# A selective scan on one core: borrowed banks for two decays, carries as a leading column, and a moved skip term

## The chip, the core and the metric

The kernel runs on one core of a Trainium2 chip. The core has five engines with a queue each: TensorE (matrix products into PSUM), VectorE, ScalarE, GpSimd and SyncE, which here issues all DMAs. They meet only through semaphores. The metric is the time of one execution on the device in microseconds (us), the median of several runs.

## The reference

Three stages follow one another on 8 x 768 tokens of 256 values: a bidirectional state-space mixer (two layers, in each a pass over two orders of the tokens, forward and backward), an attention layer and a layer of eight experts. Only the mixer is touched. Its core, cut to what matters:

```python
def step(h, t):
    d_t, B_t, C_t, x_t = t
    dA = jnp.exp(d_t[..., None] * A)
    h = dA * h + (d_t * x_t)[..., None] * B_t[:, None, :]
    y = jnp.einsum('bds,bs->bd', h, C_t)
    return (h, y)
...
xz = x @ ip; xin, z = jnp.split(xz, 2, axis=-1)
xc = silu(conv(xin) + cb)            # four taps
dbl = xc @ xp                        # step, B, C
delta = softplus(dt @ dw + db)
y = _selective_scan(xc, delta, Bm, Cm, A, dpar)   # + xc * Dpar
return y * silu(z) @ op
```

There are 512 channels, 16 states per channel and sequences of 768 steps.

## The kernel before

The mixer is `mamba`. Layers and directions give 8 stages; a stage has 16 chunks, two halves of 384 steps for each of 8 batch rows. So there are 128 rounds, one per chunk. Channels lie on the 128 partitions in 4 blocks (`MC`), time along the free axis.

A round runs over the 16 states `s`. For each state
- SyncE brings the row of B to all partitions (`b_wide`), and GpSimd multiplies it by `du` into `dbx` (L540), one of three buffers;
- ScalarE makes the decays exp(A * delta), one per block, in turn into two PSUM banks `a_bank` (L884). Decay n = 4s + c waits until scan n - 2 is done;
- VectorE scans each block (L967, `tensor_tensor_scan`) into `hs`; after the first scan of state s it multiplies the states of s - 1 by C, which TensorE has spread over the partitions in `c_bank` (L567), into `hc` (L922);
- TensorE adds `hc` into `y_bank` with a product by the identity (L576), one state later.

The scan of half 0 starts from the constant 0.0. That of half 1 starts from the end of half 0: ScalarE saves the last column of `hs` in `carry` (L833), and the scan reads its start value there with a pointer.

Beside this main line the engines work, in fixed slots of the same 16 states, on the chunk that ended (output projection, norm, residual), on the next one (projection of step, B and C, softplus, z) and on the one after it (input projection, convolution). Dicts at the head of the file (`PE_X`, `ACT_X`, `PE_SKIP`, `POOL_SKIP`, ...) say which slot has which step. These steps share two PSUM banks, `prep_bank0` and `prep_bank1` (`bank_a`, `bank_b`). On ScalarE a slot's work stands between the decays of blocks 0 and 1.

In state 1 ScalarE visits another function table (`silu`, L730 to L736): load the table, silu of the next chunk's convolution, silu of this chunk's z, load the table of exp and log again. In state 1 VectorE also multiplies the ended chunk's sum by its gated z (`gate_y`, L928). The skip term xc * Dpar is a product with a diagonal matrix into `y_bank` (L586), two blocks each in states 3 and 4; the same states hold the step projections (L652), and 5 and 6 the output projection (L675). Names with `sem.at(period, n)` are counts within a chunk; `period` may be another chunk's.

Of the kernel before, what the change touches and what calls it, by code (L numbers as in the profile page):

```python
# [35 lines left out]
PE_SKIP, PE_LOW = {3: (0, 1), 4: (2, 3)}, 2  # L36
# [3 lines left out]
PE_X = {1: (0,), 7: (1,), 8: (2,), 9: (3,)}  # L40
# [3 lines left out]
ACT_SILU = 1  # L44
# [5 lines left out]
ACT_X = {2: (0,), 9: (1, 2), 10: (3,)}  # L50
# [7 lines left out]
POOL_TAPS, POOL_SKIP, POOL_ROWS = 3, 7, 11  # L58
# [100 lines left out]
def mamba(nc, X, ident, eps5, w):  # L159
    with ExitStack() as ctx:  # L160
# [39 lines left out]
        dbx = sb("dbx", [P, 3, MC, HALF])  # L200
        hs = sb("hs", [P, 2, MC, HALF])
# [17 lines left out]
        bank_a, bank_b = (bank(f"prep_bank{i}")[:, 0:HALF] for i in range(2))  # L219
# [45 lines left out]
        a_ready = sem("a_ready", DS * MC)  # L265
# [6 lines left out]
        carry_saved = sem("carry_saved", DS)  # L272
        close_full = sem("close_full", CLOSE)
# [11 lines left out]
        halo_zeroed = plain("halo_zeroed")  # L285
        passed = plain("waits_passed")
# [53 lines left out]
        def dbx_buffer(ch, s):  # L340
            return dbx[:, (s + ch.half) % 3]

# [104 lines left out]
        def _(pool):  # L447
# [85 lines left out]
            def round_(cur, nxt, nn, prv):  # L533
                g = cur.g
                pool.wait_ge(du_ready.sem, du_ready.at(g, 1))
                for s in range(DS):
                    pool.wait_ge(b_loaded[s % SLOTS].sem, b_loaded[s % SLOTS].at(g, 16 * (s // SLOTS + 1)))
                    states = s - 2 + (cur.half == 0 and s < 2)
                    pool.wait_ge(scan_done.sem, scan_done.at(g, MC * states))
                    nc.gpsimd.tensor_tensor(dbx_buffer(cur, s), du[:, cur.half], wide(b_wide[:, s % SLOTS, :]), ALU.mult  # L540
                                            ).then_inc(dbx_ready.sem, 1)
                    prepare(s, nxt)
                    if prv is not None:
                        close(s, prv)
                    if cur.first and s == POOL_ROWS:
                        centre_w_out(cur)
                    if nn.first and s == POOL_TAPS:
                        set_taps(nn)
                    if nxt.first and s == POOL_SKIP:
                        set_skip(nxt)  # L550
# [8 lines left out]
        def _(pe):  # L559
            pe.wait_ge(mean_w_set, 1)  # L560
            pe.wait_ge(pick_set, 1)

# [37 lines left out]
            def convolve(s, ch, nxt, prv):  # L600
                g = ch.g
                for m in PE_X.get(s, ()):
                    if m == 0:
# [4 lines left out]
                        pe.wait_ge(z_read.sem, z_read.at(g - 2, MC))  # L608
                        if prv is None:
                            pe.wait_ge(close_free.sem, close_free.at(g - 3, CLOSE))  # L610
# [24 lines left out]
            def prepare(s, ch, prv):  # L635
                g, back = ch.g, ch.back
                if s == PE_LOW:
                    pe.wait_ge(xc_ready.sem, xc_ready.at(g, 1))
                    pe.wait_ge(z_read.sem, z_read.at(g - 1, MC))
                    if prv is None:  # L640
                        pe.wait_ge(close_free.sem, close_free.at(g - 2, CLOSE))
                    for k in range(MC):
                        last = nc.tensor.matmul(LOWB[0:NLOW], w_low[:, back, k, :],
                                                xc[:, ch.half, k, :], start=(k == 0), stop=(k == MC - 1))
                    last.then_inc(low_made.sem, 1)
# [78 lines left out]
        def _(act):  # L724
            nc.scalar.preload_act_table_set("natural_log_exp_and_others")
            act.wait_ge(ln_halved, 2)
            act.wait_ge(halo_zeroed, 1)

# [101 lines left out]
            def save_carry(ch, s):  # L830
                if ch.half == 0:
                    act.wait_ge(scan_done.sem, scan_done.at(ch.g, MC * (s + 1)))
                    nc.scalar.copy(carry[:, s, :], hs[:, s % 2, :, HALF - 1]).then_inc(carry_saved.sem, 1)  # L833
# [41 lines left out]

            def round_(cur, nxt, nn, prv):
# [3 lines left out]
                for s in range(DS):  # L880
                    for c in range(MC):
                        n = s * MC + c
                        act.wait_ge(scan_done.sem, scan_done.at(g, n - 1))
                        nc.scalar.activation(a_bank[n % 2][:, 0:HALF], delta[:, cur.half, c, :], ACT.Exp,  # L884
                                             scale=decay[:, cur.back, c, s:s + 1]).then_inc(a_ready.sem, 1)
                        if c == 0:
                            if s == 0 and prv is not None:
                                for m in (2, 3):
                                    read_z(cur, m)
                            if s == 0 and nxt.first:  # L890
# [11 lines left out]
                        if c == 2:  # L902
                            if s > 0:
                                save_carry(cur, s - 1)
                            elif prv is not None:
                                save_carry(prv, DS - 1)

# [9 lines left out]
        def _(dve):  # L917
            def times_c(ch, s):
# [3 lines left out]
                nc.vector.tensor_tensor(hc[:, s % 2], hs[:, s % 2], wide(c_bank[:, 0:HALF]), ALU.mult  # L922
# [29 lines left out]
            def start(c0, c1):  # L952
                pass

            def round_(cur, nxt, nn, prv):
                g = cur.g
                for s in range(DS):
                    dve.wait_ge(dbx_ready.sem, dbx_ready.at(g, s + 1))
                    if cur.half == 1:
                        dve.wait_ge(carry_saved.sem, carry_saved.at(cur.batch, min(DS - 1 + s, DS)))  # L960
                    elif s > 1:
                        dve.wait_ge(carry_saved.sem, carry_saved.at(cur.batch, s - 1))
                    dve.wait_ge(cmul_done.sem, cmul_done.at(g, s - 1))
                    for c in range(MC):
                        n = s * MC + c
                        dve.wait_ge(a_ready.sem, a_ready.at(g, n + 1))
                        nc.vector.tensor_tensor_scan(hs[:, s % 2, c, :], a_bank[n % 2][:, 0:HALF],  # L967
                                                     dbx_buffer(cur, s)[:, c, :],
                                                     0.0 if cur.half == 0 else carry[:, s, c:c + 1],
# [575 lines left out]
```

## Time and profile before

| | |
|---|---|
| Median of 3 runs | 12995.7 us (12995.3 to 12997.5) |
| Profiled execution | 12998.2 us, span of its instructions 12996.4 us |
| TensorE busy | 11539.6 us, 89% |
| VectorE busy | 11536.7 us, 89% |
| GpSimd busy | 9307.9 us, 72% |
| ScalarE busy | 8316.4 us, 64% |

The span runs from the first to the last instruction. Busy shares are means over the whole program. The mixer fills about the first 11400 us; attention and experts, which the change leaves alone, the rest. PE in the rows is TensorE, DVE VectorE, ACT ScalarE and POOL GpSimd. An idle time in square brackets is what the engine stood before the row, and behind the arrow is what ended it.

### The profile page before, as it was taken

How to read it: one execution, taken by the hardware profiler on the slowest of the kernel's cores; microseconds unless marked ns; L12 is line 12 of the kernel's file. 1: busy time of each engine (PE TensorE's matmuls, PEld its weight loads, DVE VectorE, ACT ScalarE, POOL GpSimd, SP SyncE). 2: the span in 40 equal slices, each digit the busy share in tenths (PEclk: the TensorE clock that was granted, in tenths of full speed). 3: DMA queues.
4: the chain of work that ended last, by engine and by line, in shares of the span. 5: the costliest groups of instructions: out<-in, count | busy, mean ns of one | idle time of the engine just before them, and what ended most of it. 6: DMA issues, size and time to landing. Idle time of an engine off the chain costs nothing. (4 is left out here: it accounts for less than half of the span.)

```text
span 12996.4 us, 141620 instructions
## 1 busy us (share of the span) xinstructions
PE 11539.6 (89%) x31766; PEld 5736.5 (44%) x31766; DVE 11536.7 (89%) x11680; ACT 8316.4 (64%) x15110; POOL 9307.9 (72%) x3029
## 2 busy tenths in 40 slices
PE   7999899999999999989999999999998999966888
PEld 3444444444444444444444444444444444443666
DVE  6999999999999999999999999999999999944222
ACT  6676677777667677767666677776766777711222
POOL 5887888888888888887788788888878888800000
PEclk9999999999999999999999999999999999977999
DMA  1111111111111111111111111111111111100000
GB/s 56 42 42 41 49 43 47 46 44 50 40 42 42 50 46 44 47 44 45 41 42 42 49 46 44 47 50 42 42 42 48 44 47 46 46 1 13 6 6 7
DMA packets 407011, 524.28 MB, mean 40 GB/s; under 512 B 85408, under 2 KB 387392, under 8 KB 406224
## 3 DMA queue, kind: packets, MB, share of 16 engines
q1 hardware_dynamic: 406224, 515.88, 13.5%
q8 instruction: 238, 3.90, 0.1%
q14 instruction: 549, 4.50, 0.1%
HBM read 468.51 MB, written 47.21 MB: 40 GB/s over the span
## 5 line engine op out<-in xcount | busy, mean ns | idle before, releaser
L540 POOL TENSOR_TENSOR dbx<-du,b_wide 128x1536 f32<-128x1536 f32 x2048 | 7055.1, 3452 | 1963.3 <-DVE hs L967 1958.0
L884 ACT ACTIVATE a_bank<-delta,decay 128x384 f32<-128x384 f32 x8192 | 4641.3, 583 | 3193.1 <-DVE hs L967 3178.7
L576 PE MATMUL y_bank<-hc,ident 128*128 128x512 f32 x12288 | 5830.1, 611 | 0.7 <-DVE hc L922 0.7
L967 DVE TENSOR_TENSOR_SCAN hs<-a_bank,carry,dbx 128x384 f32<-128x384 f32 x4096 | 3847.3, 1006 | 109.0 <-ACT a_bank L884 109.0
L967 DVE TENSOR_TENSOR_SCAN hs<-a_bank,dbx 128x384 f32<-128x384 f32 x4096 | 3594.1, 939 | 227.5 <-ACT a_bank L884 211.8
L922 DVE TENSOR_TENSOR hc<-hs,c_bank 128x1536 f32<-128x1536 f32 x2048 | 3555.8, 1736 | 33.3 <-PE c_bank L567 32.9
L576 PEld LDWEIGHTS y_bank<-hc,ident 128*128 128x128 f32 x12288 | 2341.0, 196 | 2335.4 <-issue 2307.3
L596 PE MATMUL prep_bank<-X,w_in 128*128 128x384 f32 x4144 | 1488.1, 492 | 36.8 <-ACT xin L748 15.2
L631 PE MATMUL prep_bank<-xin,tap_diag 128*128 128x384 f32 x3120 | 1129.8, 498 | 258.5 <-ACT prep_bank L775 250.4
L567 PE MATMUL c_bank<-bc_parts,pick 112*128 112x384 bf16 x2048 | 683.6, 334 | 742.4 <-DVE hc L922 736.9
L596 PEld LDWEIGHTS prep_bank<-X,w_in 128*128 128x128 f32 x4144 | 779.9, 191 | 803.6 <-issue 297.2
L631 PEld LDWEIGHTS prep_bank<-xin,tap_diag 128*128 128x128 f32 x3120 | 558.7, 189 | 916.9 <-ACT prep_bank L775 359.6
L496 POOL TENSOR_TENSOR tmp<-tmp,du 128x1536 f32<-128x1536 f32 x258 | 890.2, 3450 | 9.6 <-ACT du L811 7.2
L567 PEld LDWEIGHTS c_bank<-bc_parts,pick 112*128 112x128 bf16 x2048 | 198.3, 97 | 1443.4 <-DVE hc L922 1275.9
L675 PE MATMUL prep_bank<-sz,w_out 128*128 128x384 f32 x2048 | 705.5, 488 | 4.0 <-issue 4.0
L1332 POOL TENSOR_TENSOR held<-X,n 128x768 f32<-128x768 f32 x16 | 29.0, 1816 | 926.8 <-DVE n L1440 926.8
L1504 DVE SCALAR_TENSOR_TENSOR acc<-y_out,weight,acc 128x256 f32<-128x256 f32 x384 | 162.2, 478 | 491.2 <-PE y_out L1398 491.2
L675 PEld LDWEIGHTS prep_bank<-sz,w_out 128*128 128x128 f32 x2048 | 390.5, 191 | 305.1 <-issue 69.3
L506 POOL TENSOR_TENSOR du<-delta,xc 128x1536 f32<-128x1536 f32 x129 | 446.0, 3457 | 0.1
L501 POOL TENSOR_TENSOR delta<-delta,tmp 128x1536 f32<-128x1536 f32 x129 | 445.1, 3451 | 0.1
L1424 ACT ACTIVATE hg<-h_bank,b 128x384 f32<-128x384 f32 x256 | 134.8, 578 | 479.7 <-PE h_bank L1369 479.5
L652 PE MATMUL prep_bank<-low,w_step 16*128 16x384 f32 x1032 | 401.3, 508 | 40.8 <-ACT bc_parts L793 39.2
(158 smaller groups left out, 9127.3 us busy)
## 6 DMA issues: line engine op xcount, KB each, us to landing
b_wide<-b_scratch SPq DMA_DIRECT2D x2052, 192.0 KB, 3.0
fwd_scratch<-fo SPq DMA_DIRECT2D x64, 384.0 KB, 2.5
fwd_in<-fwd_scratch SPq DMA_DIRECT2D x64, 384.0 KB, 3.4
res_scratch<-fo SPq DMA_DIRECT2D x32, 384.0 KB, 3.0
res_in<-res_scratch SPq DMA_DIRECT2D x32, 384.0 KB, 3.9
w_in<-in_L_conv_in_proj SPq DMA_DIRECT2D x9, 1024.0 KB, 5.7
raw_tokens<-in_x SPq DMA_DIRECT2D x48, 128.0 KB, 2.1
out_tokens<-acc SPq DMA_DIRECT2D x16, 384.0 KB, 2.5
```

The source lines that it names most:

```text
L496: nc.gpsimd.tensor_tensor(tmp[:, :, :], tmp[:, :, :], du[:, half], ALU.add).then_inc(relu_step.sem, 1)
L501: nc.gpsimd.tensor_tensor(delta[:, half], delta[:, half], tmp[:, :, :], ALU.add).then_inc(delta_ready.sem, 1)
L506: nc.gpsimd.tensor_tensor(du[:, half], delta[:, half], xc[:, half], ALU.mult).then_inc(du_ready.sem, 1)
L540: nc.gpsimd.tensor_tensor(dbx_buffer(cur, s), du[:, cur.half], wide(b_wide[:, s % SLOTS, :]), ALU.mult).then_inc(dbx_ready.sem, 1)
L567: nc.tensor.matmul(c_bank[:, 0:HALF], pick[:, s:s + 1].broadcast_to([NLOW, P]), bc_parts[:, ch.half, :], start=True, stop=True).then_inc(c ...
L576: last = nc.tensor.matmul(y_bank[:, c:c + 512], ident[:, :], flat[:, c:c + 512], start=(s == 0), stop=(s == DS - 1))
L596: last = nc.tensor.matmul(to, w_in[:, ch.back, k, m * P:(m + 1) * P], rhs, start=(k == 0), stop=(k == KC - 1))
L631: last = nc.tensor.matmul(CONV[m], tap_diag[:, tap - 1, m, :], xin[:, m, tap:tap + HALF], start=False, stop=(tap == DCONV - 1), skip_group ...
L675: last = nc.tensor.matmul(OUT[k], w_out[:, m, k * P:(k + 1) * P], turned(ch, sz[:, ch.half, m, :]), start=(m == 0), stop=(m == MC - 1))
L884: nc.scalar.activation(a_bank[n % 2][:, 0:HALF], delta[:, cur.half, c, :], ACT.Exp, scale=decay[:, cur.back, c, s:s + 1]).then_inc(a_ready ...
L922: nc.vector.tensor_tensor(hc[:, s % 2], hs[:, s % 2], wide(c_bank[:, 0:HALF]), ALU.mult).then_inc(cmul_done.sem, 1)
L967: nc.vector.tensor_tensor_scan(hs[:, s % 2, c, :], a_bank[n % 2][:, 0:HALF], dbx_buffer(cur, s)[:, c, :], 0.0 if cur.half == 0 else carry[ ...
```

## The change

Three edits to `mamba`.

1. The two preparation banks lend themselves to the decays n = 5 and n = 6, state 1, blocks 1 and 2 (`AHEAD`). ScalarE makes them in state 0, behind its last two reads of z, which empty the banks. In state 1 it makes the decays of blocks 0 and 3, and only then visits the other table. They have a semaphore of their own (`a_ahead`). TensorE waits for the scans of these decays before it writes the banks again. The input projection of block 0 moves from state 1 to 2, its reading on ScalarE from 2 to 3.
2. `dbx`, `hs` and the decay banks get a column in front. In the banks it is zero, cleared once. In half 1 ScalarE copies the saved carries into the front column of `dbx` (`put_carry`), one state ahead; the scan then covers 385 columns from the constant 0.0, and its first result is the carry. In half 0 the scan covers columns 1 to 384, also from 0.0.
3. The skip term goes from states 3 and 4 to 7 and 8, the making of its diagonals on GpSimd from 7 to 11.

The diff, cut to its core:

```diff
-PE_SKIP, PE_LOW = {3: (0, 1), 4: (2, 3)}, 2
+PE_SKIP, PE_LOW = {7: (0, 1), 8: (2, 3)}, 2
...
-PE_X = {1: (0,), 7: (1,), 8: (2,), 9: (3,)}
+PE_X = {2: (0,), 7: (1,), 8: (2,), 9: (3,)}
...
-ACT_SILU = 1
+ACT_SILU, ACT_AHEAD = 1, 0
...
-ACT_X = {2: (0,), 9: (1, 2), 10: (3,)}
+ACT_X = {3: (0,), 9: (1, 2), 10: (3,)}
...
-POOL_TAPS, POOL_SKIP, POOL_ROWS = 3, 7, 11
+POOL_TAPS, POOL_SKIP, POOL_ROWS = 3, 11, 11
...
-        dbx = sb("dbx", [P, 3, MC, HALF])
-        hs = sb("hs", [P, 2, MC, HALF])
+        dbx = sb("dbx", [P, 3, MC, 1 + HALF])
+        hs = sb("hs", [P, 2, MC, 1 + HALF])
...
-        bank_a, bank_b = (bank(f"prep_bank{i}")[:, 0:HALF] for i in range(2))
+        prep_bank = [bank(f"prep_bank{i}") for i in range(2)]
+        bank_a, bank_b = (b[:, 1:1 + HALF] for b in prep_bank)
+        AHEAD = (ACT_SILU * MC + 1, ACT_SILU * MC + 2)
...
+        def decay_bank(n):
+            return prep_bank[n - AHEAD[0]] if n in AHEAD else a_bank[n % 2]
...
-                    nc.gpsimd.tensor_tensor(dbx_buffer(cur, s), du[:, cur.half], wide(b_wide[:, s % SLOTS, :]), ALU.mult
+                    nc.gpsimd.tensor_tensor(dbx_buffer(cur, s)[:, :, 1:], du[:, cur.half], wide(b_wide[:, s % SLOTS, :]), ALU.mult
...
                         pe.wait_ge(z_read.sem, z_read.at(g - 2, MC))
+                        pe.wait_ge(scan_done.sem, scan_done.at(g - 2, AHEAD[0] + 1))
...
                     pe.wait_ge(z_read.sem, z_read.at(g - 1, MC))
+                    pe.wait_ge(scan_done.sem, scan_done.at(g - 1, AHEAD[1] + 1))
...
-                    nc.scalar.copy(carry[:, s, :], hs[:, s % 2, :, HALF - 1]).then_inc(carry_saved.sem, 1)
+                    nc.scalar.copy(carry[:, s, :], hs[:, s % 2, :, HALF]).then_inc(carry_saved.sem, 1)
+
+            def put_carry(ch, s):
+                if ch.half == 1:
+                    act.wait_ge(carry_saved.sem, carry_saved.at(ch.batch, s + 1))
+                    act.wait_ge(scan_done.sem, scan_done.at(ch.g, MC * (s - 2)))
+                    nc.scalar.copy(dbx_buffer(ch, s)[:, :, 0], carry[:, s, :]).then_inc(carry_put.sem, 1)
...
+            def make_a(ch, n):
+                s, c = divmod(n, MC)
+                return nc.scalar.activation(decay_bank(n)[:, 1:1 + HALF], delta[:, ch.half, c, :], ACT.Exp,
+                                            scale=decay[:, ch.back, c, s:s + 1])
...
-                        act.wait_ge(scan_done.sem, scan_done.at(g, n - 1))
-                        nc.scalar.activation(a_bank[n % 2][:, 0:HALF], delta[:, cur.half, c, :], ACT.Exp,
-                                             scale=decay[:, cur.back, c, s:s + 1]).then_inc(a_ready.sem, 1)
-                        if c == 0:
+                        if n not in AHEAD:
+                            act.wait_ge(scan_done.sem, scan_done.at(g, n - 3 if n - 2 in AHEAD else n - 1))
+                            make_a(cur, n).then_inc(a_ready.sem, 1)
+                        if c == (3 if s == ACT_SILU else 0):
...
+                            if s == ACT_AHEAD:
+                                act.wait_ge(z_read.sem, z_read.at(g, MC))
+                                if prv is None:
+                                    act.wait_ge(close_free.sem, close_free.at(g - 1, CLOSE))
+                                for ahead in AHEAD:
+                                    make_a(cur, ahead).then_inc(a_ahead.sem, 1)
...
-                        if c == 2:
+                        if c == (3 if s == ACT_SILU else 2):
...
+                        if c == (0 if s == ACT_SILU else 2):
+                            put_carry(cur, s + 1) if s < DS - 1 else put_carry(nxt, 0)
...
-                nc.vector.tensor_tensor(hc[:, s % 2], hs[:, s % 2], wide(c_bank[:, 0:HALF]), ALU.mult
+                nc.vector.tensor_tensor(hc[:, s % 2], hs[:, s % 2, :, 1:], wide(c_bank[:, 0:HALF]), ALU.mult
...
+                        dve.wait_ge(carry_put.sem, carry_put.at(cur.batch, s + 1))
...
-                        dve.wait_ge(a_ready.sem, a_ready.at(g, n + 1))
-                        nc.vector.tensor_tensor_scan(hs[:, s % 2, c, :], a_bank[n % 2][:, 0:HALF],
-                                                     dbx_buffer(cur, s)[:, c, :],
-                                                     0.0 if cur.half == 0 else carry[:, s, c:c + 1],
+                        if n in AHEAD:
+                            dve.wait_ge(a_ahead.sem, a_ahead.at(g, n - AHEAD[0] + 1))
+                        else:
+                            dve.wait_ge(a_ready.sem, a_ready.at(g, n + 1 if n < AHEAD[0] else n - 1))
+                        first = 1 - cur.half
+                        nc.vector.tensor_tensor_scan(hs[:, s % 2, c, first:], decay_bank(n)[:, first:1 + HALF],
+                                                     dbx_buffer(cur, s)[:, c, first:], 0.0,
```

## Rows read from the trace of the kernel before

**Rows 1.** The head of the page: span, and busy us (share) xinstructions by engine.

```profile
span 12996.4 us, 141620 instructions
PE 11539.6 (89%) x31766; PEld 5736.5 (44%) x31766; DVE 11536.7 (89%) x11680; ACT 8316.4 (64%) x15110; POOL 9307.9 (72%) x3029
```

**Rows 2.** Busy time by stretch, gate to gate: all, then three single rounds.

```profile
core 0: us, PE busy (x) PEld busy (x) DVE busy (x) ACT busy (x) POOL busy (x), PEclk, DMA share, GB/s
228.00:11380.00 11152.00, 10114.90 (x27173) 4810.58 (x27171) 10849.60 (x10422) 7833.54 (x14351) 9169.84 (x2956) 0.98 0.15 45
...
1711.54:1797.76 86.22, 78.59 (x218) 37.87 (x218) 84.21 (x85) 63.94 (x124) 75.52 (x26) 1.00 0.17 49
...
3377.36:3465.15 87.79, 79.07 (x213) 37.11 (x212) 86.19 (x82) 59.35 (x104) 68.27 (x22) 0.98 0.13 39
3465.15:3551.71 86.56, 79.27 (x215) 37.59 (x214) 83.30 (x82) 61.73 (x121) 72.11 (x24) 0.98 0.15 45
```

**Rows 3.** Groups of instructions by line: busy us, mean ns | idle before, releasers.

```profile
L540 POOL TENSOR_TENSOR dbx<-du,b_wide 128x1536 f32<-128x1536 f32 x2048 | 7055.1, 3452 | 1963.3 <-DVE hs L967 1958.0 <-DMA b_wide<-b_scratch 3.8 <-issue 1.3
...
L967 DVE TENSOR_TENSOR_SCAN hs<-a_bank,carry,dbx 128x384 f32<-128x384 f32 x4096 | 3847.3, 1006 | 109.0 <-ACT a_bank L884 109.0
L967 DVE TENSOR_TENSOR_SCAN hs<-a_bank,dbx 128x384 f32<-128x384 f32 x4096 | 3594.1, 939 | 227.5 <-ACT a_bank L884 211.8 <-POOL dbx L540 14.0
L922 DVE TENSOR_TENSOR hc<-hs,c_bank 128x1536 f32<-128x1536 f32 x2048 | 3555.8, 1736 | 33.3 <-PE c_bank L567 32.9 <-DVE hs L967 0.4
...
L760 ACT COPY xc<-prep_bank 128x384 f32<-128x384 f32 x520 | 245.2, 472 | 20.0 <-PE prep_bank L631 20.0
L748 ACT COPY xin<-prep_bank 128x384 f32<-128x384 f32 x520 | 233.1, 473 | 9.4 <-PE prep_bank L596 9.4
...
L833 ACT COPY carry<-hs 128x4 f32<-128x4 f32 x1024 | 193.2, 189 | 1.6
```

**Rows 4.** VectorE in order of time, half 1: start us, us, instruction xcount [idle before].

```profile
3382.36 3.74 DVE L967 TENSOR_TENSOR_SCAN hs<-a_bank,carry,dbx 128x384 f32<-128x384 f32 x4 [1.60 <-ACT a_bank L884]
...
3387.66 3.74 DVE L967 TENSOR_TENSOR_SCAN hs<-a_bank,carry,dbx 128x384 f32<-128x384 f32 x4
```

**Rows 5.** VectorE in order of time, half 0: gate, visit, state 6.

```profile
3465.15 1.76 DVE L928 TENSOR_TENSOR sz<-y_bank,sz 128x1536 f32<-128x1536 f32 x1
...
3470.29 3.50 DVE L967 TENSOR_TENSOR_SCAN hs<-a_bank,dbx 128x384 f32<-128x384 f32 x4 [1.72 <-ACT a_bank L884]
3473.71 1.73 DVE L922 TENSOR_TENSOR hc<-hs,c_bank 128x1536 f32<-128x1536 f32 x1
3475.35 3.49 DVE L967 TENSOR_TENSOR_SCAN hs<-a_bank,dbx 128x384 f32<-128x384 f32 x4
...
3494.96 1.75 DVE L922 TENSOR_TENSOR hc<-hs,c_bank 128x1536 f32<-128x1536 f32 x1 [0.94 <-PE c_bank L567]
```

**Rows 6.** ScalarE in order of time, same round: the visit's start, the decays behind it.

```profile
3464.21 1.28 ACT L730 ACT_TABLE_LOAD   x1
...
3469.67 1.09 ACT L884 ACTIVATE a_bank<-delta,decay 128x384 f32<-128x384 f32 x2
```

**Rows 7.** TensorE in order of time: half 1 state 1, half 0 from state 4.

```profile
3380.99 4.17 PE L576 MATMUL y_bank<-hc,ident 128*128 128x512 f32 x6
...
3480.72 4.44 PE L576 MATMUL y_bank<-hc,ident 128*128 128x512 f32 x6
...
3491.93 2.74 PE L675 MATMUL prep_bank<-sz,w_out 128*128 128x384 f32 x8
3494.51 0.33 PE L567 MATMUL c_bank<-bc_parts,pick 112*128 112x384 bf16 x1
...
3497.25 2.74 PE L675 MATMUL prep_bank<-sz,w_out 128*128 128x384 f32 x8
```

**Rows 8.** GpSimd, then VectorE in order of time, half 0 back, states 13 and 14.

```profile
1775.85 3.48 POOL L540 TENSOR_TENSOR dbx<-du,b_wide 128x1536 f32<-128x1536 f32 x1
...
1778.88 3.50 DVE L967 TENSOR_TENSOR_SCAN hs<-a_bank,dbx 128x384 f32<-128x384 f32 x4
```

**Rows 9.** The waits, summed: engine line <- releaser: us, times, longest us.

```profile
DVE hs L967 <- ACT a_bank L884: 320.8, 245, 84.8
```

More of the change, by code:

```diff
@@ L264, in mamba @@
         du_ready = sem("du_ready", 1)
-        a_ready = sem("a_ready", DS * MC)
+        a_ready = sem("a_ready", DS * MC - 2)
+        a_ahead = sem("a_ahead", 2)
         scan_done = sem("scan_done", DS * MC)
@@ L272, in mamba @@
         carry_saved = sem("carry_saved", DS)
+        carry_put = sem("carry_put", DS)
         close_full = sem("close_full", CLOSE)
@@ L285, in mamba @@
         halo_zeroed = plain("halo_zeroed")
+        column_zeroed = plain("column_zeroed")
         passed = plain("waits_passed")
@@ L561, in _ @@
             pe.wait_ge(pick_set, 1)
+            pe.wait_ge(column_zeroed, 4)
             def widen_c(ch, s):
@@ L727, in _ @@
             act.wait_ge(halo_zeroed, 1)
+            act.wait_ge(column_zeroed, 4)
             def silu(nxt, cur):
@@ L952, in start @@
             def start(c0, c1):
-                pass
+                for b in a_bank + prep_bank:
+                    nc.vector.memset(b[:, 0:1], 0.0).then_inc(column_zeroed, 1)
+                dve.wait_ge(column_zeroed, 4)
             def round_(cur, nxt, nn, prv):
```

## The prediction

> **What bounds the kernel now.** I read the shares of the page first, then the busy time by round, then the groups by line, then the timelines of VectorE, ScalarE, TensorE and GpSimd through one round. The shares name two candidates: TensorE and VectorE are both busy for 89% of the span [rows 1]. The stretch of the 128 rounds of the state-space part (between the first and the last gating multiply) lasts 11152.0 us, and in it VectorE is busy for 10849.6 and TensorE for 10114.9 [rows 2]. So VectorE sets the pace, with 302 us idle, and TensorE is 8 to 9 us per round behind it in load. The rest of the program, 12996.4 - 11152 = 1844 us, is touched only in its fill.
>
> In a round of half 1 the groups of four scans start 5.30 us apart [rows 4], in a round of half 0 5.06 us apart [rows 5]. The work is the same; only the scan's start value differs: with a `[P,1]` pointer its mean is 1006 ns, with the constant 939 ns [rows 3]. The reader should see in rows 5 the two places where VectorE stands: 1.72 us at the table visit (1.60 in half 1 [rows 4]) and 0.94 us for the broadcast of C six states in. A round of half 1 lasts 87.8 us forward, one of half 0 86.6 forward and 86.2 back [rows 2].
>
> **Carries in a leading column.** Removed: the pointer in 64 rounds x 64 = 4096 scans. By the start distances [rows 4, 5] 5.30 - 5.06 = 0.24 us per state, over 64 x 16 = 1024 states 246 us. Added: one column to each of these scans, at 939/384 = 2.4 ns at most, 4096 x 2.4 = 10 us. Net 236 us. Bounds: nothing, if the scan over 385 columns costs what the pointer did; 4096 x 67 ns = 274 us if the column is free and the whole difference of the means goes. I take 236, since the constant form in rows 3 is the same instruction with one column less. Also added are 1024 small ScalarE copies of four carries, of the kind of the one that saves them, 189 ns each [rows 3]. One stands in each state of half 1 where half 0 has its saving copy, and half 0 already runs at 5.06 us with it, so this costs nothing; uncovered it would be 194 us. VectorE waits for the copy of state s, which is issued a state earlier, so no one is queued behind that wait. The four clears of a bank column are once per program, under 1 us.
>
> Now `hs` and `dbx` rows begin an element off and 1540 bytes apart. No row shows GpSimd writing at such a place. The nearest is ScalarE: its copy to `xin` starts three elements in, takes 473 ns, and the one to `xc`, which starts at zero, takes 472 [rows 3]. I take zero for all engines and keep GpSimd as a rival. TensorE's output at column 1 of a bank is not shown either; some 30 us of its work per round writes there, and its slack of 8 us bounds a harmless slowdown at about a quarter.
>
> **Two decays ahead of the table visit.** A decay or scan (s,c) is that of state s and block c. Before, ScalarE makes the decay (1,0), then its visit runs from 3464.21 to 3469.67, 5.46 us: two loads, two sigmoid-linear passes [rows 6]. VectorE has the scan (1,0), the gate and the multiply by C to do, then needs decay (1,1), and stands 1.72 us [rows 5]. Scans start 3.41/4 = 0.85 us apart, a multiply takes 1.65 to the next start (3470.29, 3473.71 and 3475.35). After, decays (1,1) and (1,2) lie in the preparation banks already and (1,3) goes in front of the visit, since its bank was freed by scan (0,3). Count from 3464.30, where the scan (1,0) starts, 0.85 before the gate. ScalarE: handshake and decay (1,3) to 3464.95, visit to 3470.41, saved carries (half 0 only) to 3470.55, decay (2,0) at its start distance of about 0.55 to 3471.1. VectorE: scan 0.85, gate 1.65, multiply 1.65 and three scans 2.56, together 6.71, to 3471.01. So 0.1 us stays in half 0 and none in half 1. Gain: 1.66 us on average x 128 = 212, less 64 x 0.1 = 6, less some 6 for the few rounds that already stand less there: 200 us. Bounds: 190 to 212.
>
> The page "ScalarE: Activation LUTs" of the Trainium skill (What ACT_TABLE_LOAD costs) puts about 1.38 us of draining on top of each load of 1.28. By that the visit would be 8.2 us, an estimate, and some 2.8 us of standing would be left. The row of this case has the whole visit at 5.46 us, so the trace disagrees and the row stands in the sum.
>
> What the two early decays cost: they lie in state 0 behind the two reads of z, of 0.47 us each like the copies in rows 3, so ScalarE has at most 0.94 + 2 x 0.55 = 2.0 us there between decay (0,0) and decay (0,1). The cover is VectorE's multiply and the scans around it: scan (0,0) needs decay (0,0) 0.06 + 0.58 us after scan (15,2) ends, and scan (0,1) starts 0.85 + 0.85 + 1.65 = 3.35 after that end, which leaves 3.35 - 0.64 - 0.58 = 2.1 us. Nothing is lost; without that cover, 1.1 us x 128 = 141 us. They wait for z, which is on ScalarE itself.
>
> TensorE gets new waits behind the borrowed banks: the low projection waits for scan (1,2), the first X projection for scan (1,1). From 3464.30 scan (1,2) ends 5.9 us on; TensorE comes to this point only after the broadcast for state 1 and the sum of state 0, at 4.2 + 2.9 = 7.1 us. So neither wait is ever the last. What moves is X from state 1 to 2, and ScalarE's read of it from 2 to 3, beside the halo's and the two copies of the low projection, about 0.19 + 3 x 0.47 = 1.6 us of the 2.1 that fit.
>
> **Skip term in states 7 and 8.** TensorE's load per state is 2.74 us for broadcast and sum, plus 2.58 for eight prepared products (3491.93, 3494.51 and 3497.25 in rows 7) and half of that, 1.3 to 1.4, for four or for half the skip term. Now states 3 to 6 hold steps, skip and output projection: one sum there ran for 4.44 us [rows 7] in place of the usual 2.74, and state 5 holds 2.74 + 1.4 + 2.58. TensorE may be 3.4 us behind VectorE's multiply, since three scans and one more lie between; at 3491.93 it started an output projection of 2.58 us that VectorE's multiply of 3494.96 had to outwait [rows 5, 7]. After, the lag is, state by state, against 5.06: state 2 (low and X together, 6.63) 1.9 us, state 3 1.0, state 4 0.1, 5 and 6 up to 0.9, 7 and 8 none to 0.6, state 9 1.7 (back, with the variance), conv states falling, 14 and 15 (5.33 each) 1.7. All under 3.4, so VectorE no longer stands: its 32.9 us [rows 3] and what follows them, 336.5 idle in front of the scans (109.0 + 227.5 [rows 3]) less 84.8 at the start [rows 9], 14.0 at a stage change, 205 at the visit and some 14 that stay in state 8 of the back rounds: 19 us. Gain 52 us, taken as 50; bounds 0 and 52. GpSimd's making of the skip diagonals moves from state 7 to 11, eight times in all, among its own slack.
>
> **What is late next.** TensorE now idles in one piece of 3.7 us in state 1 (from 3.0 after the multiply of state 15 to 6.7), where before it had several shorter ones, with the first X projection between. Before, its next sum after such a pause took 4.17 us, and a sum in state 4 4.44 in place of 2.74 [rows 7]: half the clock for a short while, 1.7 us of lag, once a round, and the granted clock of the round is 0.98 [rows 2]. Taken after the pause, it lifts the lag in state 2 from 1.9 to 3.6, 0.2 over what VectorE tolerates, and it makes ScalarE wait a little in states 3, 7 or 10. I put 0.3 us per round: 38 us. The visits in half 1 of the back rounds get as tight as half 0's: 5 us.
>
> **Sum.** 236 + 200 + 50 - 38 - 5 = 443 us off the profiled span of 12996.4: 12553. The profiled execution took 12998.2 us, 2.5 over the median of 12995.7; the forecast of the median is 12550 us.
>
> **Rivals.**
> The forecast: VectorE stays the bound at 5.06 us a state everywhere. 12550, between 12490 (all upper bounds, no new standing) and 12640 (0.7 us more per round). Chance 0.71.
>
> TensorE runs at half clock for twice as long in each round, because its pause is now in one piece. For it: rows 7 show the drop after a pause, and the fullest state follows directly. Against: the load per unit of time rises, so the pauses shrink in sum. Lag 3.4 us in place of 1.7, so VectorE stands 1.7 us more, 128 x 1.7 = 218: 12770. Chance 0.12. "TensorE: Matmul & The Clock Gate" in the Trainium skill (Part 1) says an idle array falls to 1.2 GHz and a busy one returns to 2.4; the trace agrees as far as 4.17 against 2.74 goes.
>
> The change doesn't do what it says: the scan over 385 columns from a constant costs what the pointer form cost. Then 236 us are missing: 12786. Against it stand 4096 constant scans at 939 ns. Chance 0.06.
>
> GpSimd writes `dbx` more slowly at odd starts. It is busy for 72.1 us of the 86.6 in a half 0 round [rows 2], 16 x 3.45 of them for `dbx`, and the load is bunched into states 8 to 12: `dbx` for state 14, begun at 1775.85, is done at 1779.3, and scan (14,0), the fourth of the group of 1778.88, starts at 1781.4 [rows 8]. That is a lead of 2.1 us behind five instructions, so it costs from about 3.45 + 2.1/5 = 3.9 us per instruction on, and from 3.45 + (87.8 - 72.7)/16 = 4.4 us it bounds at the old pace and the kernel is slower than before. At half as long again, 5.2 us, a round is 16 x 5.2 + 17 = 100 us and the time 127 x 100 + 1844 = 14550. Chance slower 0.05; in the narrow band around 4.4, or by a mix of the rivals, no change 0.02; between, at 12650 to 12900, 0.04.
>
> **How the numbers follow.** The range holds the forecast and reaches to the half clock rival: 12490 to 12790. Outside are the slower case, the band of no change and part of the mixed cases, under 0.2. 0.2%, 26 us, is about what a measurement of this kernel can tell from no change. Faster 0.93, same 0.02, slower 0.05.
>
> **What would show it.** Scans of half 1 at 939 to 942 ns; groups of scans 5.06 apart in both halves; standing at the visit 0.0 to 0.2 us at the decay (2,0) and none at (1,1); no wait of VectorE for the broadcast at state 6; `dbx` at 3.45 us; one TensorE pause of 3.7 us in state 1 and one sum of 4.2 to 4.4 a round; rounds of 83 us forward and 84.3 back. The forecast is wrong if a wait for `c_bank` appears in state 2 at more than 0.5 us, if `dbx` is over 3.6 us, or if the prepared products are over 0.4 us each.

## The result and the profile after

The changed kernel takes 12619.7 us (median of 4 runs, 12614.6 to 12623.3) against 12996.6 us before: the ratio is 0.9708, 95% interval 0.9696 to 0.9720, so 377 us are gained. Forecast were 12550 us, 70 us less, with a range of 12490 to 12790. Direction and range hold; one term of the sum was mis-sized, and the experiments below say which.

The head of the page of the changed kernel, as in [rows 1]:

```profile
span 12612.7 us, 145914 instructions
PE 11463.8 (91%) x31766; PEld 5798.5 (46%) x31766; DVE 11305.8 (90%) x11684; ACT 8438.4 (67%) x16134; POOL 9305.9 (74%) x3029
```

Busy time of the engines between the first and the last gate, then in a half 0 round (forward), a half 1 round (forward) and a back round, as in [rows 2]:

```profile
227.00:10995.00 10768.00, 10043.02 (x27170) 4874.27 (x27171) 10617.97 (x10422) 7954.43 (x15370) 9167.22 (x2956) 0.97 0.16 46
3186.43:3269.45 83.02, 77.78 (x212) 37.95 (x212) 82.82 (x82) 61.83 (x124) 71.98 (x24) 0.98 0.15 46
3269.45:3353.72 84.27, 79.00 (x212) 38.25 (x212) 82.93 (x83) 61.15 (x117) 68.38 (x22) 0.96 0.14 41
1650.94:1736.88 85.94, 80.59 (x216) 39.15 (x216) 84.00 (x84) 64.20 (x127) 75.49 (x26) 0.96 0.16 49
```

The stretch of the rounds shrank from 11152 to 10768 us, 384 us, which is the whole change of the span. The round of 83.0 us is the one that was forecast, with VectorE busy for 82.8 of it. The next one lasts 1.25 us longer, has the same VectorE work (82.93) and a lower granted clock, 0.96 for 0.98. The difference is the wait shown below.

Groups by line in the changed kernel, different shapes apart, as in [rows 3]:

```profile
L953 DVE TENSOR_TENSOR hc<-hs,c_bank 128x1536 f32<-128x1536 f32 x2048 | 3539.7, 1728 | 98.4 <-PE c_bank L576 96.0 <-DVE hs L1005 0.2
L1005 DVE TENSOR_TENSOR_SCAN hs<-a_bank,dbx 128x385 f32<-128x385 f32 x3968 | 3493.0, 936 | 12.3 <-ACT a_bank L896 11.0
L1005 DVE TENSOR_TENSOR_SCAN hs<-a_bank,dbx 128x384 f32<-128x384 f32 x3968 | 3485.1, 934 | 114.8 <-ACT a_bank L896 93.7 <-POOL dbx L548 13.9
```

From the listing with the shapes together:

```profile
L548 POOL TENSOR_TENSOR dbx<-du,b_wide 128x1536 f32<-128x1536 f32 x2048 | 7053.5, 3452 | 1589.0 <-DVE hs L1005 1587.6 <-issue 1.2 <-DMA b_wide<-b_scratch 0.2
L851 ACT COPY dbx<-carry 128x4 f32<-128x4 f32 x1024 | 193.8, 189 | 1.6
```

The scan over 385 columns from a constant takes 936 ns, the one over 384 takes 934; the pointer form of [rows 3], 1006 ns, is gone. GpSimd writes at the odd start in the same 3452 ns as before. The idle time of VectorE in front of scans fell from 336.5 us to 127.1, of which 82 are the start of the program, before the first scan. But its wait for the broadcast of C, 32.9 us before, is not gone: it is 96.0 us now.

VectorE in order of time at the start of the slower round, with the gate at 3269.45:

```profile
3271.10 1.74 DVE L953 TENSOR_TENSOR hc<-hs,c_bank 128x1536 f32<-128x1536 f32 x1
3272.76 1.80 DVE L1005 TENSOR_TENSOR_SCAN hs<-prep_bank,dbx 128x385 f32<-128x385 f32 x2
3274.48 1.88 DVE L1005 TENSOR_TENSOR_SCAN hs<-a_bank,dbx 128x385 f32<-128x385 f32 x2
3276.28 1.73 DVE L953 TENSOR_TENSOR hc<-hs,c_bank 128x1536 f32<-128x1536 f32 x1
3277.92 3.50 DVE L1005 TENSOR_TENSOR_SCAN hs<-a_bank,dbx 128x385 f32<-128x385 f32 x4
3282.76 1.75 DVE L953 TENSOR_TENSOR hc<-hs,c_bank 128x1536 f32<-128x1536 f32 x1 [1.34 <-PE c_bank L576]
```

ScalarE at the same place, the decay (1,3), the visit's two ends and the decays of state 2:

```profile
3268.72 0.58 ACT L896 ACTIVATE a_bank<-delta,decay 128x384 f32<-128x384 f32 x1
3269.32 1.28 ACT L742 ACT_TABLE_LOAD   x1
...
3273.49 1.28 ACT L748 ACT_TABLE_LOAD   x1
3274.78 1.25 ACT L896 ACTIVATE a_bank<-delta,decay 128x384 f32<-128x384 f32 x2
```

The table visit, 5.46 us as before, is hidden: the scans (1,1) and (1,2) read the preparation banks with no wait, and the scan (2,0) follows within 0.1 us. The 1.6 to 1.7 us of [rows 4, 5] are gone. A little later, among the scans of state 3, the multiply of state 2 waits 1.34 us for its broadcast.

TensorE in order of time, in the half 0 round before it, in this round, and in a back round (its gate at 1908.05):

```profile
3189.88 0.50 PE L576 MATMUL c_bank<-bc_parts,pick 112*128 112x384 bf16 x1 [3.80 <-DVE hc L953]
3190.17 4.17 PE L585 MATMUL y_bank<-hc,ident 128*128 128x512 f32 x6
...
3272.90 0.50 PE L576 MATMUL c_bank<-bc_parts,pick 112*128 112x384 bf16 x1 [3.80 <-DVE hc L953]
3273.20 5.32 PE L585 MATMUL y_bank<-hc,ident 128*128 128x512 f32 x6
3278.32 2.78 PE L654 MATMUL prep_bank<-xc,w_low 128*112 128x384 f32 x8
3280.93 1.45 PE L605 MATMUL prep_bank<-X,w_in 128*128 128x384 f32 x4
3282.22 0.33 PE L576 MATMUL c_bank<-bc_parts,pick 112*128 112x384 bf16 x1
...
1911.49 0.34 PE L576 MATMUL c_bank<-bc_parts,pick 112*128 112x384 bf16 x1 [3.80 <-DVE hc L953]
1911.66 2.74 PE L585 MATMUL y_bank<-hc,ident 128*128 128x512 f32 x6
```

Busy time and granted clock in the stretch of the 5.32 us sum:

```profile
3272.90:3278.40 5.50, 5.50 (x8) 2.35 (x9) 5.50 (x6) 3.73 (x6) 2.91 (x1) 0.50 0.11 36
```

The pauses of TensorE at this place in the kernel before, in the half 0 round of [rows 5]:

```profile
3468.63 0.34 PE L567 MATMUL c_bank<-bc_parts,pick 112*128 112x384 bf16 x1 [2.51 <-DVE hc L922]
...
3475.49 0.34 PE L567 MATMUL c_bank<-bc_parts,pick 112*128 112x384 bf16 x1 [1.37 <-DVE hc L922]
```

TensorE stands 3.8 us in one piece, as the prediction said (3.7). It is not idle for longer in sum: with X moved from state 1 to 2, the pauses of 2.51 and 1.37 us before have become one. After it the sum of state 0 takes 4.17 us in one round, where VectorE just gets through, and 5.32 in the next, all of it at a granted clock of 0.50 (1.2 GHz of 2.4). In the back round it takes 2.74 us, at full clock, behind the same pause. This execution has 126 such pauses, one a round but for the end of each layer. The sum behind them takes 5.0 to 5.3 us in 72 rounds, and these hold 94.4 of the 96.0 us of waits; it takes 3.9 to 4.4 us in 38 (1.6 us of waits) and 2.74 us in 16 (none). What decides between the rounds stays open. Behind the sum of 5.32 us the broadcast for state 2 starts at 3282.22, 4.3 us after the multiply of state 1 has ended (3276.28 + 1.65 = 3277.93). VectorE tolerates 3.4 less the broadcast itself.

### The profile page after: what moved, and what is told of

Read it like the earlier page. It is cut to its first block and busy times, and to the rows that moved or that the text cites. A ratio compares the mean times of both kernels' runs of the same rounds, so it can differ in the third digit from the quotient of the medians.

```text
span 12612.7 us, 145914 instructions
## 1 busy us (share of the span) xinstructions
PE 11463.8 (91%) x31766; PEld 5798.5 (46%) x31766; DVE 11305.8 (90%) x11684; ACT 8438.4 (67%) x16134; POOL 9305.9 (74%) x3029
## 5 line engine op out<-in xcount | busy, mean ns | idle before, releaser
L548 POOL TENSOR_TENSOR dbx<-du,b_wide 128x1536 f32<-128x1536 f32 x2048 | 7053.5, 3452 | 1589.0 <-DVE hs L1005 1587.6
L1005 DVE TENSOR_TENSOR_SCAN hs<-a_bank,dbx 128x384 f32<-128x384 f32 (+1 forms) x7936 | 6968.2, 935 | 127.2 <-ACT a_bank L896 104.7
L896 ACT ACTIVATE a_bank<-delta,decay 128x384 f32<-128x384 f32 x7936 | 4486.7, 582 | 2582.6 <-DVE hs L1005 2562.4
L1435 PE MATMUL y_out<-w,hg 128*128 128x256 f32 x1536 | 375.0, 396 | 41.5 <-DVE acc L1541 23.2
```

The lines of the kernel that those rows point to most:

```text
L548: nc.gpsimd.tensor_tensor(dbx_buffer(cur, s)[:, :, 1:], du[:, cur.half], wide(b_wide[:, s % SLOTS, :]), ALU.mult).then_inc(dbx_ready.sem, 1)
L896: return nc.scalar.activation(decay_bank(n)[:, 1:1 + HALF], delta[:, ch.half, c, :], ACT.Exp, scale=decay[:, ch.back, c, s:s + 1])
L1005: nc.vector.tensor_tensor_scan(hs[:, s % 2, c, first:], decay_bank(n)[:, first:1 + HALF], dbx_buffer(cur, s)[:, c, first:], 0.0, ALU.mult, ...
L1435: last = nc.tensor.matmul(y_tile[i], hg[:, e % 2, k, i * P:(i + 1) * P], w2[:, e, k, :], start=(k == 0), stop=(k == KC - 1))
```

## The experiments

Two theories for the 96 us. **Theory 1**: the half clock behind the long pause in state 1 puts TensorE too far back. **Theory 2**: the low projection and X in one state are too much for it at any clock. The 16 rounds with a sum of 2.74 us already speak against theory 2: they have both products in state 2 and no wait.

### Products that no one reads, in the pause (e1_busy16, e2_busy6)

```diff
+            def keep_busy(ch, count):
+                pe.wait_ge(a_ahead.sem, a_ahead.at(ch.g, 2))
+                for _ in range(count):
+                    last = nc.tensor.matmul(prep_bank[1][:, 1 + HALF:512], ident[:, :], ident[:, 0:511 - HALF],
+                                            start=True, stop=True)
+                last.then_inc(busy_done.sem, 1)
...
                     beside(s, cur, nxt, nn, prv)
+                    if s == 1:
+                        keep_busy(cur, 16)
...
+                        if n == AHEAD[1]:
+                            dve.wait_ge(busy_done.sem, busy_done.at(g, 1))
```

They go to the free columns of a preparation bank. VectorE reads that bank later, so it waits for them; e2_busy6 has 6 in place of 16. Each product counts twice in the rows (x32 for 16).

> The changed kernel, with 16 products of 127 columns of the identity, whose result no one reads, in TensorE's pause in state 1 (about 3.4 us of 3.8, from the 0.11 us per pass that such transposes take in the expert stage). All outputs stay the reference's. Theory 1: VectorE's wait for the broadcast in state 2 (96 us in sum in the changed kernel) comes from the half clock after that pause. Then the sum of state 0 takes 2.74 us in nearly every round in place of 4.2 to 5.3, the wait falls under 10 us, and the median from 12620 to about 12525. Theory 2: the low projection and X together in state 2 are too much for one state at any clock. Then the wait stays near 96 us and the median within 15 us of 12620, or rises if the extra products overrun the pause.

> As e1_busy16 with 6 such products, 1.3 us; a pause of 2.5 us is left. Theory 1: less half clock, so the wait for the broadcast lies between, 10 to 60 us, and the median at 12535 to 12590; before the change a pause of 2.5 us still brought one short stretch of half clock a round. Theory 2: 12620.

Measured: 12510.7 us (ratio to the kernel before 0.9623, 0.9607 to 0.9639) and 12538.7 us (0.9644, 0.9628 to 0.9660). VectorE's multiply in the listing of groups, with 16 products:

```profile
L963 DVE TENSOR_TENSOR hc<-hs,c_bank 128x1536 f32<-128x1536 f32 x2048 | 3550.3, 1734 | 0.2
```

With 6:

```profile
L963 DVE TENSOR_TENSOR hc<-hs,c_bank 128x1536 f32<-128x1536 f32 x2048 | 3551.4, 1734 | 20.0 <-PE c_bank L584 18.0 <-DVE hs L1017 0.7
```

TensorE with 16, in order of time:

```profile
3243.48 3.73 PE L576 MATMUL prep_bank<-ident 128*128 128x127 f32 x32
3247.45 0.34 PE L584 MATMUL c_bank<-bc_parts,pick 112*128 112x384 bf16 x1 [0.23 <-DVE hc L963]
3247.62 2.74 PE L593 MATMUL y_bank<-hc,ident 128*128 128x512 f32 x6
3250.20 2.74 PE L662 MATMUL prep_bank<-xc,w_low 128*112 128x384 f32 x8
3252.78 1.45 PE L613 MATMUL prep_bank<-X,w_in 128*128 128x384 f32 x4
3254.07 0.33 PE L584 MATMUL c_bank<-bc_parts,pick 112*128 112x384 bf16 x1
```

With the pause filled the sum takes 2.74 us, the low projection and X stand in the same state as before, and no wait for the broadcast is left at all. Theory 2 falls. With 6 products the sum still takes 4.1 to 4.4 us in 77 rounds, but more in none, and the wait is 18.0 us. The mean granted clock of the execution goes from 0.954 to 0.978 (0.968 with 6 products). The gain over the changed kernel, 12619.7 - 12510.7 = 109 us, is the 96 us of waits and 13 more; part of the 13 is seen in rounds without such a wait, which last 83.0 us behind a sum of 4.15 us and 82.8 here. This version beats both kernels.

### The broadcast ahead of X (e6_c_before_x)

```diff
-                    beside(s, cur, nxt, nn, prv)
+                    beside(s, cur, nxt, nn, prv, x=s != PE_LOW)
                     widen_c(cur, s)
+                    if s == PE_LOW:
+                        convolve(s, nn, nxt, prv)
```

> The changed kernel, with TensorE's broadcast for state 2 issued ahead of X and behind the low projection. If the broadcast's place alone makes VectorE stand, its wait (96 us) goes and the median falls to about 12530. By the lag calculation ScalarE then stands instead: X is done no earlier, ScalarE reads it in state 3 ahead of decay (3,1), so a wait of about 1 us for a decay takes the place of the wait for the broadcast, and the median stays within 25 us of 12620.

Measured: 12614.5 us, no change. The waits of VectorE, summed; then one round in order of time:

```profile
DVE hs L1008 <- ACT a_bank L899: 189.7, 167, 84.9
```

```profile
3202.17 3.50 DVE L1008 TENSOR_TENSOR_SCAN hs<-a_bank,dbx 128x384 f32<-128x384 f32 x4 [1.12 <-ACT a_bank L899]
```

The wait for the broadcast falls to 2.9 us, and the wait for decays grows by 85 us (from 104.7). ScalarE reads X in front of the decay (3,1), so a late TensorE stops VectorE by either way. This reordering inside the state only changes which wait shows it.

### The skip term back in states 3 and 4 (e3_skip_back, e8_busy_skip_back)

```diff
-PE_SKIP, PE_LOW = {7: (0, 1), 8: (2, 3)}, 2
+PE_SKIP, PE_LOW = {3: (0, 1), 4: (2, 3)}, 2
...
-POOL_TAPS, POOL_SKIP, POOL_ROWS = 3, 11, 11
+POOL_TAPS, POOL_SKIP, POOL_ROWS = 3, 7, 11
```

The first on the changed kernel, the second on e1_busy16.

> The changed kernel with the skip term back in states 3 and 4 (its diagonals in state 7). The prediction's own term for the move is 50 us, so 12670. Theory 1 expects more, as the lag left by state 2 now meets states 4 and 5: lag 3.4 at state 2, 2.5 at state 3, 3.1 at state 4, 4.7 at state 5 against 3.4 that VectorE tolerates, so 1.3 us in every round and some 0.4 behind it: 12800 to 12840, with the new wait for the broadcast at state 5 or 6. If the move was worth nothing, 12620.

> e1_busy16 with the skip term back in states 3 and 4. With the half clock gone, the lag is 1.9 us at state 2, 1.0 at 3, 1.5 at 4, 3.2 at 5, 3.4 at 6, against 3.4 less the broadcast's own 0.2: up to 0.2 us a round, 12511 + 0 to 60, so about 12540. In e3_skip_back the same edit cost 182 us over the changed kernel. If the skip term's place costs that by itself, 12690.

Measured: 12801.5 us, 182 us over the changed kernel, and 12563.7 us, 53 us over e1_busy16. VectorE's waits in e3_skip_back:

```profile
DVE hc L953 <- PE c_bank L576: 214.3, 225, 1.7
DVE hs L1005 <- ACT a_bank L896: 137.4, 200, 84.9
```

So the same edit has two prices. At full clock in state 1 the place of the skip term is worth 53 us; where the half clock has already put TensorE back, 182. VectorE in order of time in a forward round of e8_busy_skip_back, states 5 to 7:

```profile
3279.73 3.50 DVE L1017 TENSOR_TENSOR_SCAN hs<-a_bank,dbx 128x385 f32<-128x385 f32 x4
3283.26 1.75 DVE L963 TENSOR_TENSOR hc<-hs,c_bank 128x1536 f32<-128x1536 f32 x1
3285.28 3.51 DVE L1017 TENSOR_TENSOR_SCAN hs<-a_bank,dbx 128x385 f32<-128x385 f32 x4 [0.27 <-ACT a_bank L906]
3288.71 1.73 DVE L963 TENSOR_TENSOR hc<-hs,c_bank 128x1536 f32<-128x1536 f32 x1
3290.66 3.51 DVE L1017 TENSOR_TENSOR_SCAN hs<-a_bank,dbx 128x385 f32<-128x385 f32 x4 [0.22 <-ACT a_bank L906]
```

Against start distances of 3.41 and 1.65, the multiply of 3283.26 is 0.12 us late and the scans behind it 0.37 and 0.30 us. That is 0.8 us a round, or 51 us over 64 forward rounds; these last 83.6 us on average where e1_busy16 has 82.8.

### The pointer alone (e4_busy_pointer)

```diff
-                        first = 1 - cur.half
+                        first = 1
...
-                                                     dbx_buffer(cur, s)[:, c, first:], 0.0,
+                                                     dbx_buffer(cur, s)[:, c, first:],
+                                                     0.0 if cur.half == 0 else carry[:, s, c:c + 1],
```

with the call of `put_carry` and the wait for it taken out, on e1_busy16.

> e1_busy16 with the scans of half 1 started from the saved carry by the pointer again, over 384 columns, and without the copies into the leading column; the two early decays, the skip term's place and the 16 products stay. Against e1_busy16 (12511) it prices the pointer alone. By the start distances of the kernel before (5.30 against 5.06 us per state, less the added column) 236 us: 12745 to 12750. By the difference of the mean durations, 4096 x 67 ns = 274: 12785. If the column and its copies cost as much as they save: 12511.

Measured: 12744.5 us, 233.8 more than e1_busy16. The scans of half 1 and the gate in its listing, then two groups of scans in order of time:

```profile
L1016 DVE TENSOR_TENSOR_SCAN hs<-a_bank,carry,dbx 128x384 f32<-128x384 f32 x3968 | 3718.8, 994 | 6.8 <-ACT a_bank L906 6.0
L969 DVE TENSOR_TENSOR sz<-y_bank,sz 128x1536 f32<-128x1536 f32 x128 | 222.0, 1734 | 31.1 <-PE y_bank L593 31.1
```

```profile
3146.50 3.74 DVE L1016 TENSOR_TENSOR_SCAN hs<-a_bank,carry,dbx 128x384 f32<-128x384 f32 x4
...
3151.80 3.74 DVE L1016 TENSOR_TENSOR_SCAN hs<-a_bank,carry,dbx 128x384 f32<-128x384 f32 x4
```

The groups start 5.30 us apart again. The start distances gave about the right price (236). The 233.8 are not the pointer alone: the gate waits 31.1 us in sum for the last sum of the round, 6.1 in e1_busy16, and some shorter waits are smaller in return, so the price holds to within some 25 us. The difference of the mean durations (274) is further off: 994 here for the same form that had 1006, so such means move by some ns from one execution to another.

### Without the early decays (e5_no_early, e10_no_early_busy)

```diff
-        AHEAD = (ACT_SILU * MC + 1, ACT_SILU * MC + 2)
+        AHEAD = ()
...
-                        if c == (3 if s == ACT_SILU else 0):
+                        if c == 0:
...
-PE_X = {2: (0,), 7: (1,), 8: (2,), 9: (3,)}
+PE_X = {1: (0,), 7: (1,), 8: (2,), 9: (3,)}
```

and likewise `ACT_X`; the leading column and the skip term's place stay. e10_no_early_busy has, besides, products in the pause, behind X (`keep_busy` as in the diff of the next section):

```diff
                     beside(s, cur, nxt, nn, prv)
+                    if s == 1:
+                        keep_busy(9)
```

> The changed kernel without the two early decays: all decays in their two banks, the table visit between decays (1,0) and (1,1), X back in state 1 and its reading in state 2. The leading column and the skip term's place stay. The prediction's term for the early decays, 200 us, gives 12820. By the lag calculation part of it was paid back by the wait for the broadcast in state 2, 96 us, which goes here together with the single long pause: 128 x 1.66 = 212 less 96, so 12730 to 12745, with VectorE standing 1.6 to 1.8 us a round for decay (1,1) and hardly for the broadcast.

> e5_no_early with 9 products of 128 columns of the identity in the second preparation bank, behind X in state 1. It says whether the 204 us between e5_no_early (12714) and e1_busy16 (12511) belong to the early decays or partly to the filling by itself. e5_no_early has no wait for the broadcast (0.4 us), so TensorE's clock should cost it nothing: 12714, within 8 us, and the early decays at full clock are worth 204 us. If the filling brings something of its own, 12690 or less.

Measured: 12714.4 and 12713.4 us. From the listing of groups of e5_no_early:

```profile
L992 DVE TENSOR_TENSOR_SCAN hs<-a_bank,dbx 128x384 f32<-128x384 f32 x8192 | 7178.9, 936 | 337.6 <-ACT a_bank L893 321.2 <-POOL dbx L547 13.8
L943 DVE TENSOR_TENSOR hc<-hs,c_bank 128x1536 f32<-128x1536 f32 x2048 | 3539.5, 1728 | 0.4 <-DVE hs L992 0.4
```

No wait for the broadcast is left, and the standing at the visit is back. The early decays bring 12714.4 - 12619.7 = 95 us in the changed kernel. With the pause filled in both, they bring 12713.4 - 12510.7 = 203 us, the 200 that the prediction gave them. In e5_no_early the sum behind the pause is slow in 73 rounds and in e10_no_early_busy in none, yet the filling by itself brings 1 us: there is no wait for the broadcast to remove. The decays and the move of X went back together, so no run prices them apart. And the other two parts alone, before to e5_no_early, bring 13000.5 - 12714.4 = 286 us; with 234 for the pointer, 52 are left for the skip term's place.

### The filled pause in the kernel before (e7_before_busy, e9_before_busy_twice)

```diff
+            def keep_busy(count):
+                for _ in range(count):
+                    nc.tensor.matmul(bank_b[:, 0:P], ident[:, :], ident[:, :], start=True, stop=True)
...
+                    if s == 2:
+                        keep_busy(6)
                     beside(s, cur, nxt, nn, prv)
+                    if s == 1:
+                        keep_busy(9)
```

e7_before_busy has the 9 in state 1 alone.

> The kernel before, with 9 products of 128 columns of the identity into the second preparation bank, behind X in state 1 (about 2 us of its pause of 2.5). Theory 1: the half clock in state 1 or 4 of the kernel before also comes from that pause, and with it the wait for the broadcast at state 6 of half 0. Then that wait, 33 us, and the decays behind it, some 19 us, shrink to under 20 in sum and the median from 12997 to 12945 to 12970. If the load of states 3 to 6 makes that wait at full clock too, 12997 stays.

> e7_before_busy with 6 more such products in state 2, ahead of the low projection, which fills TensorE's wait of 1.4 us there. In e7_before_busy the sum of state 3 in half 0 still took 4.4 us, behind waits of 2.0, 0.5, 1.4, 0.3 and 0.3 us. If the half clock in half 0 comes from the wait of state 2, that sum takes 2.74 us now, the wait for the broadcast at state 6 goes (38 us and the decays behind it) and the median falls from 13001 to 12945 to 12965. If it stays at 13001 with the slow sum in place, the cause lies in the waits of states 0 and 3. The extra products put the low projection off by 1.3 us; that alone should cost nothing.

Neither brought what theory 1 expected: 13000.8 us (ratio 1.000, 0.9991 to 1.001) and 13000.5 us (the same interval); the wait for the broadcast is 37.9 and 35.6 us against 32.9. TensorE in e9_before_busy_twice, half 0, states 1 to 4:

```profile
3298.34 0.34 PE L571 MATMUL c_bank<-bc_parts,pick 112*128 112x384 bf16 x1 [0.50 <-DVE hc L930]
...
3308.39 1.55 PE L656 MATMUL prep_bank<-low,w_step 16*128 16x384 f32 x4 [0.28 <-ACT bc_parts L801]
3310.25 0.34 PE L571 MATMUL c_bank<-bc_parts,pick 112*128 112x384 bf16 x1 [0.32 <-DVE hc L930]
3310.43 4.44 PE L580 MATMUL y_bank<-hc,ident 128*128 128x512 f32 x6
```

The slow sum of half 0 stands where it stood in [rows 7], although no wait over 0.5 us is left in the 12 us before it. The slow sum in state 1, which [rows 7] show in half 1, is gone from every round, but it never cost anything: in the kernel before, forward rounds of half 1 last 87.8 us with it and without it. So the half clock of half 0 in the kernel before does not come from the pauses in states 1 and 2. Whether the wait of 1.99 us in state 0 brings it was not tried; it stays open.

## Why the prediction was right or wrong

**Right: the bound and its pace.** VectorE bounds both kernels, and where nothing holds it a forward round takes 83.0 us and a back round 84.3 (that from 1908.05), as said.

**Right: the carries.** Forecast 236 us, measured 234 (e4_busy_pointer). The start distance came back to 5.30 us, which is the direct proof; that the two totals agree within 2 us is partly luck, as 25 us of another wait lie in the measured one. The scan of 385 columns takes 936 ns, that of 384 takes 934, so the column costs 2 ns where 2.4 was the bound; the 1024 copies of 189 ns cost nothing that can be seen, and GpSimd's multiply did not move (3452 ns). The rivals of the 385-column scan and of GpSimd's slow writing are out.

**Right as a gross term: the early decays.** Forecast 200 us. The standing at the visit is gone, and 203 us come out where TensorE is kept at full clock (e10_no_early_busy against e1_busy16). In the changed kernel 95 are left of it, since the longer pause takes the rest back. The visit measured 5.46 us again, and no standing is left. The Trainium skill's page "ScalarE: Activation LUTs" (What ACT_TABLE_LOAD costs) puts about 1.38 us of draining on each load, by which some 2.8 us of standing a round would have been left, an estimate; the trace disagrees.

**Right by size, with another reach than said: the skip term.** Forecast 50 us; 52 by e5_no_early and 53 by e8_busy_skip_back. The sentence "All under 3.4, so VectorE no longer stands" held for full clock only, as in e1_busy16. In the changed kernel the skip term's move also kept another 130 us from being lost (182 in e3_skip_back).

**Wrong: "I put 0.3 us per round: 38 us".** This is the mis-sized term. The mechanism was named: a single pause of 3.7 us (3.8 measured), a slow sum behind it, the fullest state after that. But the size of the slowdown was taken from the rows of the kernel before, 4.17 and 4.44 us for a sum, 1.7 us of lag. Behind the longer pause the sum takes up to 5.32 us, 2.6 over 2.74, and the lag in state 2 is then 4.3 us, not 3.6. The prediction's own sign of a wrong forecast came, a wait for `c_bank` in state 2 of more than 0.5 us: it is 1.34 us in the round shown. VectorE waits 96.0 us in sum, and the whole effect is worth 109 us (e1_busy16). With 109 in place of 38 the sum gives 12621 us, against 12619.7. The rival of "half clock for twice as long in each round", at chance 0.12 and 12770, had the right mechanism and too high a price: it takes hold in 72 of 128 rounds and was priced as if in all, at 1.7 us of standing a round where the wait measures 1.34.

**The parts add up at full clock.** 234 + 203 + 53 = 490 us, and e1_busy16 is 12999.7 - 12510.7 = 489 us faster than the kernel before in the same set of runs. The forecast of the same parts was 236 + 200 + 50 - 5 = 481; no run prices the 5 us alone.

**Slips in the working that moved nothing.** "All upper bounds" do not give the 12490 of the range: 274 + 212 + 52 = 538 us would give 12458. TensorE is not "8 to 9 us per round behind it in load": (10849.6 - 10114.9)/128 = 5.7 us, while 8.1 us is its own idle time in a round [rows 2], 5.7 in the changed kernel. GpSimd's busy time in a half 0 round is 72.1 us, not the 72.7 of the second sum; its limit stays at 4.4 us.

## What to carry to other kernels

Hiding a stop of the bounding engine can move other work: here X went a state later, and two pauses of TensorE became one of 3.8 us. Where TensorE runs close behind and its granted clock falls after a pause, what a shorter pause cost is too low a price. Half the clock for all of its next work in each round was an upper bound here, as 72 of 128 rounds paid it. Then ask how far TensorE may lag before someone waits. The reordering tried within the full state did not help, as two engines wait for the same late work; filling the pause did, even with products that no one reads.

## What was not expected of the hardware

- 16 products whose results are dropped, 3.7 us of TensorE a round, make the kernel 109 us faster, and 6 of them 81 us.
- In the kernel before, 15 such products a round cost nothing and gain nothing (13000.5 against 13000.2 us in the same set of runs), and so do 9 in e5_no_early.
- In e9_before_busy_twice a sum takes 4.44 us although TensorE had no wait over 0.5 us in the 12 us before it. In the changed kernel 16 sums take 2.74 us although each follows a pause of 3.8 us.
- Scans whose start value comes by a `[P,1]` pointer start 0.06 us further apart than scans from a constant (5.30 against 5.06 us for four and a multiply); carrying the value in through a first column costs 2 ns.
